# Setup of a graph kernel with the per-chunk work behind its search, and the pair pass's gather shared with a second queue

**Profile.** One profiled execution on the slowest core, in us unless ns is written; L12 is line 12 of the kernel. 1 busy time (PEld: TensorE's weight loads), 2 busy tenths in 40 slices (PEclk: granted clock), 3 DMA queues, 4 the chain that ended last, 5 costly groups with the idle time before them and its releaser, 6 DMA issues. The chain is left out here.

```text
span 11193.5 us, 112702 instructions
## 1 busy us (share of the span) xinstructions
PE 4269.3 (38%) x19462; PEld 2952.0 (26%) x19462; DVE 3428.9 (31%) x7386; ACT 3213.1 (29%) x7261; POOL 8132.7 (73%) x8241
## 2 busy tenths in 40 slices
PE   1222222342222324233333433343363334334687
PEld 0111111221111112111111333333353333333576
DVE  4000001210001112000001422222245677777898
ACT  3333333343333334333333300000030111111465
POOL 4777777657777775777777677777757777777676
PEclk5555555665555555555555555556675555555799
DMA  3333333233333333333333222222215555555444
GB/s 105 80 81 81 81 81 81 76 89 81 81 81 81 81 80 101 81 81 81 81 81 81 59 54 54 54 54 54 54 49 149 157 159 162 166 165 166 150 168 133
DMA packets 702798, 1071.72 MB, mean 96 GB/s; under 512 B 164740, under 2 KB 547065, under 8 KB 675209
## 3 DMA queue, kind: packets, MB, share of 16 engines
q0 software_dynamic: 323616, 664.87, 23.2%
q10 hardware_dynamic: 247712, 225.10, 6.1%
q1 hardware_dynamic: 130793, 174.77, 4.9%
HBM read 904.67 MB, written 161.05 MB: 95 GB/s over the span
## 5 line engine op out<-in xcount | busy, mean ns | idle before, releaser
L460 POOL DMA_INDIRECT big<-table_parts,tile_cols x4596 | 4361.4, 949 | 1565.0 <-issue 1401.6
L641 PE MATMUL psum<-big 128*128 x4992 | 1715.4, 503 | 4020.0 <-SPq L472 3108.4
L641 PEld LDWEIGHTS psum<-big 128*128 128x128 bf16 x4992 | 668.4, 140 | 4997.2 <-issue 2815.1
L460 POOL DMA_INDIRECT big<-ptable,tile_cols x1563 | 1513.8, 969 | 499.2 <-issue 476.3
L460 POOL DMA_INDIRECT big<-table,tile_cols x1532 | 1457.1, 951 | 469.8 <-issue 467.3
L596 ACT ACTIVATE big<-big,ones 128x2048 bf16<-128x2048 bf16 x312 | 624.4, 2001 | 3588.4 <-PE psum L641 2391.4
L589 ACT ACTIVATE big<-iota_col,dl_tab 128x128 bf16<-128x128 f32 x4992 | 1490.7, 387 | 33.3 <-PEq L765 12.9
L1656 PE MATMUL psum<-acc,big 128*128 x3328 | 786.9, 420 | 1221.1 <-DVE big L1632 1208.9
L618 DVE TENSOR_REDUCE acc<-psum 128x128 f32<-128x384 f32 (+1 forms) x196 | 109.7, 560 | 3568.8 <-PE psum L644 1787.9
L713 PE MATMUL psum<-big 128*128 x3328 | 755.2, 420 | 1160.8 <-SPq L472 625.1
L1656 PEld LDWEIGHTS psum<-acc,big 128*128 128x128 f32 x3328 | 703.3, 316 | 1304.4 <-issue 1304.2
(11 more groups left out here) (301 smaller groups left out, 4288.2 us busy)
## 6 DMA issues: line engine op xcount, KB each, us to landing
big<-table_parts SPq DMA_DIRECT2D x11904, 0.8 KB
big<-dl_rows ACTq DMA_DIRECT2D x104, 1024.0 KB
zrows<-big ACTq DMA_DIRECT2D x104, 1024.0 KB
big<-zrows SPq DMA_DIRECT2D x104, 1024.0 KB
big<-table_parts,tile_cols POOLq DMA_INDIRECT x4596
big<-table SPq DMA_DIRECT2D x3968, 0.5 KB
table_parts<-big SPq DMA_DIRECT2D x42, 672.0 KB, 3.5
big<-ptable,tile_cols POOLq DMA_INDIRECT x1563
```

The costliest lines, as they stand in the source:

```text
L460: pool.indirect_dma_start(out=slots[:, t % (groups * GT), 0:width], out_offset=None, in_=tab, in_offset=bass.IndirectOffsetOnAxis(ap=idx_t ...
L641: last = nc.tensor.matmul(held, m, rows_t, start=False, stop=False, skip_group_check=True)
```

**Starting point.**

| what | value |
|---|---|
| time, median of 3 (lowest to highest) | 11152.95 us (11151.71 to 11161.23) |
| the profiled execution's own time, its span | 11195.27 us, 11193.5 us |
| setup: first find issue, last find issue | 18.4 us, 200.8 us |
| find: issue to landing, median | 2.5 us |
| setup, VectorE busy in 150 to 200 us, 200 to 250 us | 18.7 us, 42.2 us of 50 |
| layer norm's variance of one chunk: statistics, aggregation | 1.44 us, 0.58 us |
| pair pass: first and last gather issue | 8413.8 us, 10402.9 us |
| pair pass, 9800 to 10000 us: GpSimd, VectorE, TensorE busy | 152.0, 150.9, 82.0 us of 200 |
| pair pass, VectorE's waits for landed rows, in all | 302.6 us |
| line 506: one row's issue on SyncE, median | 0.225 us, and 0.029 us for its register move |

**Computes.**

```python
edge_index = jnp.stack([src, dst])
h = jnp.maximum(_layernorm(x), 0.0)
# layer 0: the degree of each node scales its row; rows are gathered by source, summed by destination
deg = segment_sum(ones, d); dinv = rsqrt(deg)          # d, s: edges and self loops
out = segment_sum((h @ W)[s] * (dinv[s] * dinv[d])[:, None], d) + b
...
# layer 3, per edge
hihj = jnp.concatenate([x[src], x[dst]], axis=-1)
z = jnp.einsum('ed,hdk->ehk', hihj, Wg) + bg           # statistics over all edges, silu,
h = segment_sum(a[:, :, None] * silu(bn(z)), dst)      # weighted sum by destination
```

**Change tried.** In the setup, the degree, its root and reciprocal, the scaling, the three parts and the store of chunk t-2 (ScalarE's and SyncE's share: t-3) move into round t of the search. The first four chunks get found buffers of their own, so GpSimd issues find 0 to 3 before the loop; get keeps its place at the head of each loop round. In the pair pass SyncE fetches the last tile of one group in eight (24 tiles) into four slots beside the ring; the table of slots gets their addresses by eight small VectorE operations in the setup.

```diff
+    Z_SIDE_EVERY = 8
+    Z_SIDE_FIRST = Z_SIDE_EVERY + Z_LEAD
+    Z_SIDE = list(range(Z_SIDE_FIRST, TGROUPS - Z_RGROUPS + Z_LEAD + 1, Z_SIDE_EVERY))
+    Z_SIDE_SLOTS, SIDE_TILES = 4, Z_SIDE_EVERY * GT
...
+        FOUND_EARLY = 4
+        def found_at(c):
+            return c if c < FOUND_EARLY else c % 2
...
-            return no < PASSES - 1 and g in SIDE
+            return g in (SIDE if no < PASSES - 1 else Z_SIDE)
...
                 def find(c):
-                    if c >= 2:
-                        pool.wait_ge(s_low, c - 1)
+                    if 2 <= c < FOUND_EARLY + 2:
+                        pool.wait_ge(found_in[c % 2], 16 * CW * (c // 2))
+                    if c >= FOUND_EARLY:
+                        pool.wait_ge(s_low, c - 3 if c < FOUND_EARLY + 2 else c - 1)
...
-                find(0)
-                find(1)
+                for c in range(FOUND_EARLY):
+                    find(c)
                 pool.wait_ge(s_wrows, 4 * 16)
                 pool.wait_ge(s_item, 1)
-                for t in range(max(IG, CHUNKS - 2)):
+                for t in range(max(IG, CHUNKS - FOUND_EARLY)):
                     if t < IG:
                         get(t)
-                    if t + 2 < CHUNKS:
-                        find(t + 2)
+                    if t + FOUND_EARLY < CHUNKS:
+                        find(t + FOUND_EARLY)
...
+                def weigh_and_part(c):
+                    at = slice(c * CW, (c + 1) * CW)
+                    dve.wait_ge(s_cnt, c + 1)
+                    nc.vector.reciprocal(dinv[:, at], dinv[:, at]).then_inc(s_dve, 1)
+                    dve.wait_ge(s_dve, 4 + 10 + c + 1)
+                    dve.wait_ge(*ln.done(c))
+                    hc = windows(acc, c * CW, CW)
+                    nc.vector.tensor_tensor(hc, hc, over_f(dinv[:, at]), ALU.mult).then_inc(s_table, 1)
+                    dve.wait_ge(s_table, c + 1)
+                    parts.rest(dve, c, c % 2)
+                    parts.low(dve, c, c % 2, c % 4, c // 4)
+
-                for t in range(max(CHUNKS, IG + 2)):
+                for t in range(CHUNKS + 2):
+                    if t >= 2:
+                        degrees(t - 2)
                     if t + 1 < CHUNKS:
                         dve.wait_ge(ln.s_mv, ln.base + t + 1)
                         ln.variance(dve, t + 1, (t + 1) % 2)
...
                         find_dl(t - 1)
                     if 2 <= t < IG + 2:
                         keep_dl(t - 2)
-                for t in range(CHUNKS + 2):
-                    if t < CHUNKS:
-                        dve.wait_ge(*ln.done(t))
-                        hc = windows(acc, t * CW, CW)
-                        nc.vector.tensor_tensor(hc, hc, over_f(dinv[:, t * CW:(t + 1) * CW]), ALU.mult).then_inc(s_table, 1)
-                    if 1 <= t <= CHUNKS:
-                        dve.wait_ge(s_table, t)
-                        parts.rest(dve, t - 1, (t - 1) % 2)
                     if t >= 2:
-                        parts.low(dve, t - 2, t % 2, (t - 2) % 4, (t - 2) // 4)
+                        weigh_and_part(t - 2)
...
-                relay_rows(sp, no, Z_RGROUPS, Z_LEAD, s_added, PSLOTS)
+                relay_rows(sp, no, Z_RGROUPS, Z_LEAD, s_added, PSLOTS, side_rows(no, ptable, z_side, ACW, 2, 4 * ACW))
```

More of the change, by code:

```diff
@@ L81, in gnn_kernel @@
     SIDE_SPAN = SIDE_EVERY * GT * P
+    Z_SIDE_EVERY = 8
+    Z_SIDE_FIRST = Z_SIDE_EVERY + Z_LEAD
+    Z_SIDE = list(range(Z_SIDE_FIRST, TGROUPS - Z_RGROUPS + Z_LEAD + 1, Z_SIDE_EVERY))
+    Z_SIDE_SLOTS, SIDE_TILES = 4, Z_SIDE_EVERY * GT
+    SIDE_SHIFT, SIDE_FACTOR, SIDE_FROM = 16, -(-(1 << 16) // SIDE_TILES), 2
+    SIDE_OFFSET = SIDE_FROM * SIDE_TILES - Z_SIDE_FIRST * GT - GT + 1
+    assert all((t + SIDE_OFFSET) * SIDE_FACTOR >> SIDE_SHIFT == (t + SIDE_OFFSET) // SIDE_TILES for t in range(NI))
+    assert (NI + SIDE_OFFSET) * SIDE_FACTOR < 1 << 24 and Z_LEAD == LEAD
     SIDE_BASE = (SIDE_FIRST + 1) * GT * P - SIDE_SPAN
+    Z_SIDE_SPAN = Z_SIDE_EVERY * GT * P
+    Z_SIDE_BASE = (Z_SIDE_FIRST + 1) * GT * P - Z_SIDE_SPAN
     assert SIDE_FIRST == RGROUPS and RGROUPS - SIDE_EVERY == LEAD and SIDE_BASE + len(SIDE) * SIDE_SPAN <= E
+    assert Z_SIDE_BASE + len(Z_SIDE) * Z_SIDE_SPAN <= E
+    assert len(Z_SIDE) <= len(SIDE) <= 32 and max(Z_SIDE) * GT + GT < NT
     CHUNKS = NW // CW
@@ L161, in gnn_kernel @@
         SMALL_AT = RB + OB + WB + 224
+        Z_SIDE_AT = RB + OB + WB
+        z_side = big[:, Z_SIDE_AT:Z_SIDE_AT + Z_SIDE_SLOTS * ACW].rearrange("p (u f) -> p u f", f=ACW)
+        assert Z_SIDE_SLOTS * ACW <= 224 + 11 * (NW + 1)
         assert ONE_AT + BODY * P <= SMALL_AT and STAT_AT + NPARTS * NI // 2 <= SMALL_AT + 11 * (NW + 1)
@@ L187, in gnn_kernel @@
         side_tab = sb("side_numbers", [64 + len(SIDE), P], i32)
-        side_of = [side_tab[64 * k:64 * k + len(SIDE), :] for k in range(2)]
+        side_of = [side_tab[32 * k:32 * k + n, :] for k, n in enumerate((len(SIDE), len(SIDE), len(Z_SIDE)))]
         rows_all = sb("rows", [13, max(7 * SCW, NI // 2, PLAN_HALVES * PLAN_WORDS)])
@@ L285, in gnn_kernel @@
             "edges_before_summed", "row_pointers", "item_tiles"))
-        s_tabs, s_tabt, s_tabk, s_win, s_act, s_table = (sem(n) for n in (
-            "item_numbers", "item_numbers_transposed", "item_numbers_kept", "item_numbers_in", "setup_act", "first_table"))
+        s_tabs, s_tabt, s_deg, s_win, s_act, s_table = (sem(n) for n in (
+            "item_numbers", "item_numbers_transposed_and_kept", "degrees_kept", "item_numbers_in", "setup_act", "first_table"))
         s_dlrow, s_tr, s_kept, s_dlkept = (sem(n) for n in ("dl_row", "transposed", "weights_kept", "dl_kept"))
@@ L325, in gnn_kernel @@
         ring_field_at = small[:, 7, 2 * CW + 2 * IG:2 * CW + 3 * IG]
+        side_q, side_n = (small[:, 7, 2 * CW + k * IG:2 * CW + (k + 1) * IG].bitcast(i32) for k in (3, 4))
+        side_is, side_step = small[:, 7, 2 * CW + 5 * IG:2 * CW + 6 * IG], small[:, 9, RG + 6 * IG:RG + 7 * IG]
+        assert 2 * CW + 6 * IG <= NW + 1 and RG + 7 * IG <= NW + 1
         plan_t = onehot_flat[0:IG, 4 * P:4 * P + P // HALF * PLAN_WORDS].bitcast(i32).rearrange("g (a k) -> g a k", k=PLAN_WORDS)
@@ L332, in gnn_kernel @@
         no_dst = work[0:BODY, 0, 2 * F:3 * F]
-        found = ring_flat[:, 0:2 * CC].rearrange("p (b k f) -> p b k f", b=2, f=F)
-        found_i = found.bitcast(i32)
+        FOUND_EARLY = 4
+        EARLY_AT = RB + 8 * P
+        found = [chunk_of.rearrange("p (k f) -> p k f", f=F) for chunk_of in (
+            ring_flat[:, 0:CC], ring_flat[:, CC:2 * CC], big[:, EARLY_AT:EARLY_AT + CC], big[:, EARLY_AT + CC:EARLY_AT + 2 * CC])]
+        found_i = [rows_of.bitcast(i32) for rows_of in found]
+        def found_at(c):
+            return c if c < FOUND_EARLY else c % 2
         lower = work[:, 2:4, :].rearrange("p b (k f) -> p b k f", f=F)
@@ L493, in fetch @@
             def fetch(sp, g):
-                k, j = g // SIDE_EVERY, g % SIDE_EVERY
-                if k >= len(SIDE):
+                tiles, every = (SIDE, SIDE_EVERY) if no < PASSES - 1 else (Z_SIDE, Z_SIDE_EVERY)
+                k, j = g // every, g % every
+                if k >= len(tiles):
                     return
-                t = SIDE[k] * GT + GT - 1
-                for e in range(j * P // SIDE_EVERY, (j + 1) * P // SIDE_EVERY):
+                t = tiles[k] * GT + GT - 1
+                slot = t % RSLOTS if no < PASSES - 1 else (k + SIDE_FROM) % Z_SIDE_SLOTS
+                for e in range(j * P // every, (j + 1) * P // every):
                     if e % SIDE_LOAD == 0:
@@ L505, in fetch @@
                     at = numbers[e % SIDE_LOAD] // size
-                    sp.dma_start(slots[e:e + 1, t % RSLOTS, 0:width], flat[:, bass.ds(at, width)]).then_inc(s_side, 16)
+                    sp.dma_start(slots[e:e + 1, slot, 0:width], flat[:, bass.ds(at, width)]).then_inc(s_side, 16)
             return fetch
@@ L762, in gnn_kernel @@
         SW = CC * NPARTS // 2
-        parts = Parts(0, lambda c: windows(acc, c * CW, CW), (0, SW, 2 * SW, RB + 8 * P), (3 * SW, 3 * SW + CC))
+        LE_AT = SLOTS * ACW
+        REST_AT = LE_AT + SW
+        LATE_AT = LE_AT + LE_END + P // 2 + 2 * P
+        assert 2 * CC + 4 * P <= LE_AT - TB * P and LE_AT - TB * P + SW <= LE_AT and REST_AT + CC <= LE_AT + LE_END
+        assert LATE_AT + CC <= RB and EARLY_AT + 2 * SW <= RB + OB
+        parts = Parts(0, lambda c: windows(acc, c * CW, CW), (LE_AT - TB * P, LE_AT, EARLY_AT, EARLY_AT + SW), (REST_AT, LATE_AT))
         ln = LayerNorm(0, is_node, to_acc, [wide[:, 3, 2 * CW * k:2 * CW * (k + 1)] for k in range(3)])
@@ L794, in find @@
                 def find(c):
-                    if c >= 2:
-                        pool.wait_ge(s_low, c - 1)
+                    if 2 <= c < FOUND_EARLY + 2:
+                        pool.wait_ge(found_in[c % 2], 16 * CW * (c // 2))
+                    if c >= FOUND_EARLY:
```

(79 more changed lines are left out.)

**Estimate beforehand.** Both changed stages were taken as bound by GpSimd's issue of indirect DMAs. The pair pass's -30 us and the setup's +22 us summed to -8 us, 11145 us, 8 in 10 between 11122 and 11166.

**After the run.** The edit hardly moved the run time (-0.17%).

The changed kernel takes 11137.24 us (median of 30 runs, 11133.0 to 11142.97) against 11155.5 us before (median of 30, 11151.09 to 11164.19): 18.3 us less. The ratio is 0.9983 with a 95% interval of 0.9977 to 0.9989, so it is faster, by 0.17%.

What follows compares the result with a forecast made beforehand.

Steps and rivals of the forecast that it cites:

- The pair pass: Pair pass: SyncE takes 24 of 1,563 tiles from GpSimd at 1.27 us each, and its fetches hide: -30 us.
- Taking turns: Setup search: get(t-1) behind find(t+2), which waits for chunk t's count, makes GpSimd and VectorE alternate: rounds about 20 us, against 11.9.
- the term of +22 us: Setup: seven longer search rounds and four shorter rounds end the parts at about 277 us, 22 us later than before.
- The forecast's terms: Search round: finds 9.4 us, get's landing 2.5, find_dl and keep_dl 0.6, scaling and parts 3.5, degrees 0.4, variance 2.2, count 1.1.
- The four rounds of the tail: Setup's end: four shorter rounds of VectorE with ScalarE's roots, from chunk 11's count at 232 us to about 277 us.
- The path to the slower side: Setup: later landings or ScalarE converts make rounds 24 us, adding 28 us: 11173 or 11180 us; slower by over 0.2%: chance 0.09.
- The path to 11083 us: Setup: if find_dl seldom has to wait, it gains about 40 us; chance of faster by over 0.2%: 0.19.

Runs made afterwards that it cites:

- reordered kernel: The whole change with each get issued one loop round earlier on GpSimd, so get(t-1) stands ahead of find(t+2): 11079.21 us, ratio 0.9929 against the kernel before.
- two early chunks: The whole change with two chunks' finds issued early instead of four, so find(t+2) stands behind get(t): 11104.78 us, ratio 0.9951 against the kernel before.

**Why the prediction was right, and where a size was off.**

**The cause.** The change gained 18.3 us because the pair pass gained about 29 and the setup lost about 10. With the pair pass part alone the kernel took 11127.58 us against 11156.7. With the setup part alone it took 11165.66, and its first pass started 10.1 us late; the interval of that time's ratio, 0.9998 to 1.0017, holds 1, but the whole change is also 9.7 us slower than the pair pass part alone, with no overlap of their runs. The setup lost although the change moved 43 us of work behind the search, because GpSimd's issue order made the search take turns with VectorE. With each get (GpSimd's fetch of the items' rows) issued one round earlier, and nothing else altered, the same kernel took 11079.21 us and started its first pass 58.8 us sooner. The gain that the hiding should have brought was there, and the order of two lines gave it away.

**The pair pass: right.** The prediction said that GpSimd's issue of gathers, 1.27 us for each, sets the stage's length, that 24 of them go, and that SyncE's row fetches hide: -30 us. With that part alone the difference was -29.1 us. Between the first and last gather the traces before and after differ by 32.7 us, as far as two single traces can tell; of that 3.0 us came back at the end, as the last item was added 19.3 us after the last gather instead of 16.3.

**Taking turns: right.** The prediction was that find_dl, in which VectorE reads what a get fetched, waits for a get that stands behind a find in GpSimd's order, that this find waits until VectorE has counted a chunk, and that a round therefore grows from 11.9 to about 20 us. The trace shows 18.85 us (seven rounds from the count that starts at 93.40 us to that at 225.37), with 9.8 us of VectorE's and 7.9 us of GpSimd's time lost in each. The reordered kernel shows that the order is the cause.

**The setup's size: off.** The step that missed is the term of +22 us; it was +10 in the trace. Chunk 4 was counted at 94.5 us instead of 93, chunk 11 at 226.4 instead of 232, since each of the seven rounds was about one us shorter than forecast. The forecast's terms add up to 19.7 us and it went on with "about 20". Of the terms the seven finds took 8.8 us and not 9.4, as none of them was stretched, scaling and parts 3.3 and not 3.5, and the degrees 0.14 and not 0.4; against that, 0.3 us passed between the count and the first find, which the sum left out. The four rounds of the tail took 40.3 us, not 45. So the last part ended at 266.7 us and not at 277. From there to the first gather it was 11.0 us, where the prediction, by carrying its 22 us over whole, kept the 12.5 of before. These come to 1.5 - 7.1 - 4.7 - 1.5 = -12 us, the whole of 22 - 10.

**The sum.** -30 + 22 = -8 us was forecast, 11145 us; -18.3 was measured, 11137.24 us, inside the range of 11122 to 11166, and 0.17% is within the 0.2% that was held the likeliest. The 10 us between -8 and -18.3 come from the setup's term, as the pair pass's was within one. A small change was thus forecast as the sum of two opposite terms, and both were there. The path to the slower side, rounds of 24 us, did not come about: they were shorter than forecast, not longer. The path to 11083 us, find_dl seldom waiting, did not come about in the changed kernel either; with each get one round earlier, find_dl waits 23.7 us in all instead of 82.0, and the time is 11079.21 us.

**What to carry to other kernels.**

When a producer engine works ahead for one consumer with two kinds of requests, draw for each wait what stands ahead of it in the producer's queue: giving one kind a longer lead (four finds early) puts the other kind (get) further back, and a loop closes that neither engine's busy time shows. Look for it in the timeline as two engines whose idle times alternate, and mend the order before counting what the overlap should bring. And where a stage is bound by the number of issues of one engine, the gain of moving some of them to another queue can be read straight from the rows: count times pitch.

**What the runs showed of the hardware that was not expected.**

GpSimd's issue of an indirect DMA took 0.94 to 0.95 us in all nine issues of the round of the changed kernel from 94.73 us on. VectorE was idle during most of them; the first began during a reduction with one input. Where one began while VectorE ran a 128x896 fp32 operation with two inputs in SBUF, it took 1.39 and 1.47 us in the rounds shown of the reordered kernel and 1.65 and 1.82 us in that with two early chunks. The setups of the six traces hold 78 such issues, of 1.20 to 1.83 us. Each of them ended 0.81 to 0.83 us after VectorE's operation did, wherever in that operation it began: the issue behaves as if it waited for VectorE to finish. Only issues that began in the operation's last 0.02 us, and one that began together with it, took 0.94 to 0.95 us. Issues that began during the layer norm's statistics took 0.94 to 0.95 us too. The Trainium skill (page "SBUF — State Buffer", section "SBUF: two separate sides") says that VectorE and GpSimd share a pair of ports as an exclusive lock, and that a VectorE operation with two SBUF inputs takes it only against a GpSimd operation that reads SBUF. The pattern of the stretched issues fits that, if an indirect DMA's issue, with its indices in SBUF, counts as such a read; no run here took the two apart. The Trainium skill (page "Perfetto Trace Analysis", section "DMA Instruction — SWDGE (GPSIMD)") says that the profile's end of such an instruction is that of writing descriptors, not of moving data. The trace agrees: the get issued at 103.49 us is shown as 0.95 us long, and its data released VectorE at 106.08 us, 2.6 us after the issue began.

Single traces of one kernel's unchanged stages differ by more than a change like this moves: from the first gather of the first pass to the first of the pair pass, under the same code, it was 8146.2 us before, 8142.6 after and 8125.4 with the pair pass part alone. Part of it is the length of a gather's issue: in the pair pass it has a mean of 964 to 969 ns in the traces before, after, with the setup part alone and with each get earlier, and of 957 and 958 ns with two early chunks and with the pair pass part alone. The traced executions of the first four took 24 to 40 us more than the medians of their kernels, those of the other two 0 to 3 us more. Why the issue's length differs stays open. A difference of two traces is evidence only next to medians of several runs.
